# A decoder layer on one core: the downward expert products of batches 2 and 3 in three single-pass parts

### What is the reference?

```python
x1 = silu(einsum('td,ehd->teh', xf, w_gate))
x3 = einsum('td,ehd->teh', xf, w_up)
expert_out = einsum('teh,edh->ted', x1 * x3, w_down)
routed = einsum('te,ted->td', comb, expert_out)
shared = silu(xf @ sh_gate.T) * (xf @ sh_up.T) @ sh_down.T
x = layernorm(x + routed + sgate * shared)
```

### What was edited?

The weighted hidden products of the first four pairs of batches 2 and 3 stay in the ring: GpSimd writes them in place. ScalarE rounds each to an fp32r high part, VectorE subtracts it and writes the low part; the same is done once for the downward weights of those pairs. TensorE then forms each of these downward products as high x high, high x low and low x high. The fifth pair stays fp32. The new tiles lie where tiles of earlier stages lay, which is where the new waits on earlier work come from. The first expert loop that has the new work is that of batch 2.

```diff
         wqkv = place_qkv[:].rearrange("p (k f) -> p k f", k=KC)
         wout = sb("wout", [P, KC, C])
         bout = sb("bout", [P, C])
+        with nc.sbuf_tensor("wd_high", [P, NF, C], F32R) as wd_high:
+            pass
         place_gu = sb("wgu_expo_silu", [P, 2 * NF * C])
         wg_nat = place_gu[:, 0:NF * C].rearrange("p (f c) -> p f c", f=NF)
         wu_nat = place_gu[:, NF * C:2 * NF * C].rearrange("p (f c) -> p f c", f=NF)
+        with nc.sbuf_tensor("hid_high", [P, NF, S], F32R) as hid_high:
+            pass
         place_d = sb("wd_hid", [P, NF * C])
         wd_nat = place_d[:].rearrange("p (k f h) -> p k f h", k=KC, f=NF)
         gw_nat = sb("gw_nat", [NW, C])
...
         inv3 = sb("inv3", [P, 3])
         cexp = sb("cexp", [P, 1])
+        with nc.sbuf_tensor("hid_low", [P, NF, S], F32R) as hid_low:
+            pass
         qs = sb("qs", [P, 3, 2 * S])
         qm = sb("qm", [P, 3, 2 * S])
         k8 = sb("k8", [P, KC, S], BF16)
...
         wghigh, wuhigh, wglow, wulow = (m[:, i * KC * NF * P:(i + 1) * KC * NF * P].rearrange("p (k f h) -> p k f h", k=KC, f=NF)
                                         for m in (whigh, wlow) for i in range(2))
         x2high = sb("x2high", [P, KC, S], F32R)
+        with nc.sbuf_tensor("wd_low", [P, NF, C], F32R) as wd_low:
+            pass
         wdT = sb("wdT", [P, NF, C])
         gwT = sb("gwT", [P, KC, NW])
         x2T = sb("x2T", [P, 2, KC, S])
...
         rarg_done, rtanh_done, comb_done = sem("router_arg_done"), sem("router_tanh_done"), sem("comb_done")
         comb_written, cb_done = sem("comb_written"), sem("cb_done")
         silu_done, hid_done = sem("silu_done"), sem("hid_done")
+        hid_high_done, hid_low_done = sem("hidden_high_done"), sem("hidden_low_done")
+        wd_high_done, wd_low_done = sem("down_weights_high_done"), sem("down_weights_low_done")
         yo_done, out_done = sem("yo_done"), [sem(f"out_done{i}") for i in range(2)]
         dve_step = sem("dve_step")
         NP2 = NF // 2
+        PARTED = NP2 - 1
+        highs_after = (((), (), (), (0, 1), (2, 3)), ((), (), (), (0, 1, 2), (3,)))
+        lows_after = (((), (), (), (0,), (2,)), ((), (), (), (0, 1, 2), (3,)))
         cuts_s = (0, 2, 4, 6, 7, 9, 11, 13, 14, 16, 16)
         assert len(cuts_s) == 2 * NP2 + 1 and cuts_s[-1] == NSF
         block = es.enter_context(nc.Block())
...
                 if f == 0:
                     pool.wait_ge(cb_done, 16 * (b + 1))
-                    if b >= 1:
-                        full(pool, ("y", b - 1, QT - 1))
-                    else:
-                        full(pool, ("wt", NWT - 1))
-                        full(pool, ("wt", NWT - 2))
+                if b == 0 and f == 0:
+                    full(pool, ("wt", NWT - 1))
+                    full(pool, ("wt", NWT - 2))
+                elif f == (PARTED if b >= SPLIT else 0):
+                    full(pool, ("y", b - 1, QT - 1))
                 n = b * NP2 + f
                 read_out(pool, ("u", b, f))
                 weight = cb[:, 2 * f:2 * f + 2, :] if 2 * f < NE else cb[:, NE:NE + 1, :].broadcast_to((P, 2, S))
-                pool.tensor_tensor(hid[:, 2 * f:2 * f + 2, :], hid1[:, n % RING, :, :], weight, ALU.mult).then_inc(hid_done, 1)
+                dst = hid1[:, n % RING, :, :] if b >= SPLIT and f < PARTED else hid[:, 2 * f:2 * f + 2, :]
+                pool.tensor_tensor(dst, hid1[:, n % RING, :, :], weight, ALU.mult).then_inc(hid_done, 1)
             on_grid(0, 0)
             on_grid(1, 1)
...
                         act.wait_ge(scaled[kind], B)
                 act.activation(whigh[:, n * 512:(n + 1) * 512], place_t[:, n * 512:(n + 1) * 512],
                                ACT.Copy).then_inc(whigh_done, 1)
+
+            def high_hidden(b, f):
+
+                act.wait_ge(hid_done, b * NP2 + f + 1)
+                if f == 0:
+                    full(act, ("y", b - 1, QT - 1))
+                act.copy(hid_high[:, 2 * f:2 * f + 2, :], hid1[:, (b * NP2 + f) % RING, :, :]).then_inc(hid_high_done, 1)
+
+            def high_down_weights(f):
+
+                if f == 0:
+                    full(act, ("av", B - 1, 1))
+                act.copy(wd_high[:, 2 * f:2 * f + 2, :], wdT[:, 2 * f:2 * f + 2, :]).then_inc(wd_high_done, 1)
             def silus(b, f):
                 n = b * NP2 + f
...
                         for n in range(NWG * (f - 1) // (NP2 - 1), NWG * f // (NP2 - 1)):
                             high_weights(n)
                     silus(b, f)
+                    if b == SPLIT and f < NP2 - 1:
+                        for n in ((0, 1), (2,), (3,))[f - 1]:
+                            high_down_weights(n)
+                    if b >= SPLIT:
+                        for n in highs_after[b - SPLIT][f]:
+                            high_hidden(b, n)
                     if b >= 1 and f <= QT:
                         norm_out(b - 1, f - 1)
                     if b + 2 == B and f == 1:
...
                 dve.wait_ge(xhigh_done, b - SPLIT + 1)
                 dve.tensor_tensor(x2low[:, :, :], x2T[:, b % 2, :, :], x2high[:, :, :].bitcast(F32),
                                   ALU.subtract).then_inc(xlow_done, 1)
+
+            def hidden_low(b, f):
+
+                dve.wait_ge(hid_high_done, (b - SPLIT) * PARTED + f + 1)
+                if b == SPLIT and f == 0:
+                    dve.wait_ge(quantized[1], B)
+                    dve.wait_ge(quantized[2], B)
+                    dve.wait_ge(q_staged, B - 2)
+                part = slice(2 * f, 2 * f + 2)
+                dve.tensor_tensor(hid_low[:, part, :], hid1[:, (b * NP2 + f) % RING, :, :], hid_high[:, part, :].bitcast(F32),
+                                  ALU.subtract).then_inc(hid_low_done, 1)
+
+            def down_weights_low(f):
+
+                dve.wait_ge(wd_high_done, f + 1)
+                if f == 0:
+                    full(dve, ("y", SPLIT - 1, QT - 1))
+                part = slice(2 * f, 2 * f + 2)
+                dve.tensor_tensor(wd_low[:, part, :], wdT[:, part, :], wd_high[:, part, :].bitcast(F32),
+                                  ALU.subtract).then_inc(wd_low_done, 1)
             def hidden(b, f):
                 n = b * NP2 + f
...
                     residual1(b)
                 adjacency_sum(b)
                 residual2(b)
+                if not nxt:
+                    hidden_low(b - 1, 3)
                 if nxt:
                     topk_rounds(b + 1, cuts[1], cuts[1] + 1)
                 norm2(b)
...
                         row_maxima(b + 2, cuts_s[2 * f], cuts_s[2 * f + 1])
                         if f == 2 or f == 4:
                             split_maxima(b + 2, f // 4)
+                    if b == SPLIT and f >= 2:
+                        for n in ((0, 1), (2,), (3,))[f - 2]:
+                            down_weights_low(n)
                     hidden(b, f)
+                    if b >= SPLIT:
+                        for n in lows_after[b - SPLIT][f]:
+                            hidden_low(b, n)
                     if second:
                         row_maxima(b + 2, cuts_s[2 * f + 1], cuts_s[2 * f + 2])
                     elif nxt and f == 0:
...
                         adjacency(b + 1)
                     elif nxt and f == 3:
                         residual1(b + 1)
+                        hidden_low(b, 1)
                     if second and f + 1 < NP2:
                         topk_rounds(b + 1, cuts[2] + f, cuts[2] + f + 1)
             for t in range(QT):
...
                 if b == 0 and t == 0 and first == 0:
                     read_out(pe, ("wt", NWT - 1))
                     read_out(pe, ("wt", NWT - 2))
+                if b == SPLIT and t == 0 and first == 0:
+                    pe.wait_ge(wd_low_done, PARTED)
                 for f in range(first, last):
+                    parted = b >= SPLIT and f < 2 * PARTED
                     if t == 0 and f % 2 == 0:
-                        pe.wait_ge(hid_done, NP2 * b + f // 2 + 1)
-                    ins = pe.matmul(dst[:, 0:C], hid[:, f, t * P:(t + 1) * P], wdT[:, f, :],
-                                    start=(f == 0), stop=(f == NF - 1))
+                        if parted:
+                            pe.wait_ge(hid_low_done, PARTED * (b - SPLIT) + f // 2 + 1)
+                        else:
+                            pe.wait_ge(hid_done, NP2 * b + f // 2 + 1)
+                    tokens = slice(t * P, (t + 1) * P)
+                    if parted:
+                        terms = [(a[:, f, tokens], w[:, f, :])
+                                 for a, w in ((hid_high, wd_high), (hid_high, wd_low), (hid_low, wd_high))]
+                    else:
+                        terms = [(hid[:, f, tokens], wdT[:, f, :])]
+                    for n, (a, w) in enumerate(terms):
+                        ins = pe.matmul(dst[:, 0:C], a, w, start=(f == 0 and n == 0),
+                                        stop=(f == NF - 1 and n == len(terms) - 1))
```

### Where does the old version spend its time?

How to read it: one execution, slowest core, us unless ns; L and a number is a source line. 1 busy time by engine, 2 the same in 40 slices (tenths; PEclk the granted TensorE clock), 3 DMA queues, 4 the chain that set the end, 5 groups by cost and what they waited for, 6 DMA issues and landing times.

```text
span 240.8 us, 4046 instructions
## 1 busy us (share of the span) xinstructions
PE 218.0 (91%) x1362; PEld 158.8 (66%) x1370; DVE 185.4 (77%) x568; ACT 120.3 (50%) x213; POOL 94.2 (39%) x99
## 2 busy tenths in 40 slices
PE   7999997879877779999899999998998999999991
PEld 2554674735444247878565777776566999889980
DVE  5299689999699892999989679999986778572123
ACT  2454366889788814015877356369554220213100
POOL 8400037648036404152461244349552065121621
PEclk9999999999999976999999999999999999999999
DMA  4799100000000100500001033000000500007001
GB/s 139 250 353 281 60 8 14 23 0 3 0 3 0 34 16 2 197 0 0 4 16 34 0 93 149 3 0 1 3 0 2 219 23 1 0 4 241 3 0 44
DMA packets 12207, 13.39 MB, mean 56 GB/s; under 512 B 2445, under 2 KB 11418, under 8 KB 11674
## 3 DMA queue, kind: packets, MB, share of 16 engines
q1 hardware_dynamic: 12186, 13.13, 17.3%
HBM read 11.18 MB, written 1.09 MB: 51 GB/s over the span
## 4 chain that ended last, share of the span: by engine, by line
PE 70%; DVE 17%; ACT 6%; issue 5%; another core or an unknown queue 1%; POOL 1%; POOLq 0%; DVEq 0%; ACTq 0%
PE MU L1275 13%; PE MG L1275 13%; DVE negm L870 5%; PE MU L1288 4%; PE AV L1232 4%; PE MG L1288 4%; PE SA L1198 3%; PE AV L1112 3%; PE SA L1288 3%; PE ST L1217 3%; ACT wgu_expo_silu L611 2%; PE MG L1147 2%; PE AV L1257 2%; PE MU L1147 2%; DVE top L790 2%
## 5 line engine op out<-in xcount | busy, mean ns | idle before, releaser
L870 DVE TENSOR_REDUCE negm<-SA 128x2 f32<-128x512 f32 x64 | 41.0, 684 | 7.1 <-remote 6.8
L611 ACT ACTIVATE wgu_expo_silu<-ST,cexp 128x512 f32<-128x512 f32 x64 | 39.8, 685 | 8.5 <-PE ST L1217 8.5
L470 POOL TENSOR_TENSOR wd_hid<-hid,cb 128x512 f32<-128x512 f32 x20 | 25.6, 1296 | 46.1 <-DMA cb<-comb_dram 26.7
L639 ACT ACTIVATE wgu_expo_silu<-MG 128x512 f32<-128x512 f32 x20 | 12.0, 598 | 46.8 <-PE MG L1275 46.8
L417 POOL TENSOR_TENSOR qs<-qs,qm 128x512 f32<-128x512 f32 x11 | 14.0, 1272 | 53.3 <-DVE qm L841 48.3
L1217 PE MATMUL ST<-qx,kmask 128*128 128x256 bf16 x128 | 22.8, 275 | 8.5 <-ACT wgu_expo_silu L611 6.5
L790 DVE MAX8 top<-work 128x8 f32<-128x256 f32 x72 | 26.8, 413 | 0.0
L948 DVE TENSOR_TENSOR hid<-MU,wgu_expo_silu 128x512 f32<-128x512 f32 x20 | 13.8, 689 | 16.3 <-PE MU L1275 14.1
L447 POOL TENSOR_TENSOR rstd<-vare,halfneg 128x2 f32<-128x2 f32 (+1 forms) x16 | 10.2, 640 | 39.6 <-DVE vare L895 39.5
L795 DVE MATCH_REPLACE8 work<-top,work 128x256 f32<-128x256 f32 x64 | 25.7, 409 | 0.0
L1217 PEld LDWEIGHTS ST<-qx,kmask 128*128 128x128 bf16 x128 | 9.9, 97 | 21.4 <-ACT wgu_expo_silu L611 15.0
(11 more groups left out here) (208 smaller groups left out, 477.2 us busy)
## 6 DMA issues: line engine op xcount, KB each, us to landing
cb<-comb_dram SPq DMA_DIRECT2D x4, 1152.0 KB, 5.7
x_sb<-in_x_dram SPq DMA_DIRECT2D x2, 512.0 KB, 5.2
wgu_expo_silu<-in_L_ffn_w_gate_dram SPq DMA_DIRECT2D x1, 1024.0 KB, 8.6
wgu_expo_silu<-in_L_ffn_w_up_dram SPq DMA_DIRECT2D x1, 1024.0 KB, 7.3
wd_hid<-in_L_ffn_w_down_dram SPq DMA_DIRECT2D x2, 512.0 KB, 5.5
out_dram<-yo SPq DMA_DIRECT2D x8, 128.0 KB, 1.7
wqkv_avT_attn<-in_L_attn_W_qkv_dram SPq DMA_DIRECT2D x1, 512.0 KB, 5.0
kmask<-k SPq DMA_DIRECT2D x32, 16.0 KB, 1.8
```

What stands on the lines that cost most here:

```text
L470: pool.tensor_tensor(hid[:, 2 * f:2 * f + 2, :], hid1[:, n % RING, :, :], weight, ALU.mult).then_inc(hid_done, 1)
L611: release(act.activation(expo[:, h % ER, :, :], src[:, :].rearrange("p (t s) -> p t s", t=QT), ACT.Exp, scale=cexp[:, 0:1]), ("st", b, h))
L870: release(dve.tensor_reduce(negm[:, t, h:h + 2], src[:, :].rearrange("p (h s) -> p h s", h=2), AX.X, ALU.max, negate=True), ("s", b, i))
```

### How long did it take before?

| | |
|---|---|
| median of 3 runs | 240.29 us (238.73 to 242.64) |
| profiled execution | 242.54 us, span 240.8 us, granted clock 0.986 |
| TensorE (PE) busy | 218.0 us, 91% of the span |
| VectorE (DVE) busy | 185.4 us, 77% |
| ScalarE (ACT) busy | 120.3 us, 50% |
| GpSimd (POOL) busy | 94.2 us, 39% |
| chain that ended last | PE 70%, DVE 17%, ACT 6%, issue 5% |

### What was predicted before the run?

The prediction took TensorE to bound the last 40 us, with VectorE's chain to the last batch's x2 close beside it. It summed 240.3 + 4.6 + 0.3 = 245.2 us, range 242.6 to 248.6.

### What happened to the run time?

Run time went up by 3.6%.

| | before | after |
|---|---|---|
| median | 240.65 us (238.73 to 242.64, 4 runs) | 249.99 us (247.32 to 251.13, 4 runs) |
| profiled execution, span | 242.54 us, 240.8 us | 247.32 us, 245.5 us |
| mean granted clock of the profiled execution | 0.986 | 0.981 |
| TensorE (PE) busy | 218.0 us, 91% | 216.9 us, 88% |
| VectorE (DVE) busy | 185.4 us, 77% | 194.2 us, 79% |

The ratio is 1.0362, 95% interval 1.029 to 1.0435: slower. TensorE has a little less work, and VectorE's share of the chain rose by 7 points while TensorE's fell by 8.

What follows compares the result with a forecast made beforehand.

Steps and rivals of the forecast that it cites:

- The first term: Batch 2's downward products wait for VectorE's late low part: +4.6 us before the last x2 is transposed.
- The second term: Last batch's downward products: a 1.5 us stall for the first low part against 1.1 to 1.3 us saved, about +0.3 us.

### Why was the prediction right in direction and too low?

The prediction expected 245.2 us, 4.9 us more than before, in a range of 242.6 to 248.6 us. The kernel became 9.3 us slower and lies above that range.

**Main cause.** The change made the kernel slower (240.65 to 249.99 us, ratio 1.0362) because TensorE waits for low parts that VectorE writes late: 2.0 and 1.8 us in batch 2's downward products, 1.9 us in batch 3's. With those waits taken away and every part still written, the kernel took 242.54 us against 239.78 us for the kernel before, and by the traces 5.8 of 7.4 us were gone. With the cheaper products alone and no parts written, it took 240.88 us against 240.59 us. So the three products are not the loss, and of the added work itself only VectorE's delay of the last x2 remains, 2.38 us.

**The products are cheaper, as forecast.** The prediction priced three parts at 0.35 us against 0.43 us for one fp32 product. The last stretch of twelve products shows it: 34 records in 4.47 us after the change (ten products in parts, two fp32), where 24 fp32 records took 5.19 us before. The Trainium skill, "FP8 and Floating Point Precision", section "TensorE Precision Notes", says that a true fp32 product takes four passes of the array. The rows agree only nearly: three passes cost 0.35 / 0.43 = 0.82 of the fp32 product, not 0.75.

**The first term held: +4.6 us forecast, +4.73 us measured,** from batch 2's router weights to the transposition of the last x2 (the input of the last batch's expert products). The prediction followed VectorE's order. Five added operations fall behind the third hidden product, the residual chain slips by 2.4 us, the last low part is written in the gap ahead of x2, and TensorE still has 3.3 us of products to do then. In the traces that chain ends 2.35 us later and the products behind that part take 3.62 us. When that one low part was moved ahead of the residual, the last x2 was transposed 1.30 us sooner, so VectorE's order did hold TensorE up there.

The 2.4 us came out partly by luck. Before the change VectorE's residual operation (pre) ran beside GpSimd's weighing and was long:

```profile
203.20 1.92 DVE L925 SCALAR_TENSOR_TENSOR pre<-pre,rstd,adjs 128x256 f32<-128x256 f32 x2
```

After it, two weight parts and one low part (1.25 us) were long instead:

```profile
191.67 2.05 DVE L992 TENSOR_TENSOR wd_low<-wdT,wd_high 128x512 fp32r<-128x512 f32 x2
...
203.65 1.22 DVE L958 SCALAR_TENSOR_TENSOR pre<-pre,rstd,adjs 128x256 f32<-128x256 f32 x2
```

The adjacency sum ahead of the residual began 3.05 us later, not 2.4 us, and the residual operation gave 0.70 us back. The prediction also counted eleven added VectorE operations and eight products ahead of the last part; the traces have twelve (568 operations before, 580 after) and six. Neither count enters its sum.

**The second term failed: +0.3 us forecast, +2.65 us measured,** from the last x2 to the last batch's first residual sum. The prediction set a wait of 1.5 us in the last batch against 1.1 to 1.3 us saved by cheaper products, and left the lowered clock behind such a wait out of its sum, though it named it at 2 to 3 us.

- The wait was 1.9 us. The low part ran beside GpSimd's weighing of the hidden products and held the chain for 0.94 us instead of 0.60 us.
- The granted clock fell to 0.50, its lower level, just behind the wait. The first pair's products took 1.96 us against 1.73 us for the dearer fp32 ones, the twelve gate records behind them 2.56 us against 1.42 us, and the up records 1.50 us against 1.41 us. Only the products after that gained, 0.72 us. The sum is 1.91 + 0.23 + 1.14 + 0.09 - 0.72 = 2.65 us.
- The saving was smaller. In the two runs whose cheaper products waited for no part, this stretch was only 0.76 and 0.78 us shorter than before.

With TensorE kept busy in the waits by products that go nowhere, the gate records took 1.42 us again and this stretch was 1.6 us shorter, with every part as late as it was. In batch 2 the fall cost nothing in the profiled run, since a wait followed it; with parts in batch 2 alone, the fall came after that wait and cost 1.6 us more (25 records in 5.21 us instead of 3.62 us).

The Trainium skill, "TensorE: Matmul & The Clock Gate", section "What's actually happening", says that a gate grants the clock by how busy the engine has been recently, and that where the transition lands varies from run to run. These traces agree as far as they go: the same wait of 2.0 us was followed by a clock of 0.51 within a microsecond in one kernel and by none in another, where the clock stayed at 1.00 until 206 us.

**What is not settled.** The traces account for 4.73 + 2.65 = 7.4 us, and the medians differ by 9.3 us (interval of the ratio: 7.0 to 10.5 us of 240.65 us). The remaining 1.9 us lies ahead of these stretches or in executions without a trace. In the profiled runs the router weights of batch 2 came anywhere from 181.17 to 184.96 us, behind work that the change doesn't touch: the start varied by about a microsecond, and a fall of the clock between 72 and 96 us was there in some and not in others. The profiled execution of the changed kernel had no such fall, took 247.32 us at a mean clock of 0.981 and was its fastest; the other three took 249.73 to 251.13 us at 0.966 to 0.974. The profiled execution of the kernel before had one, worth about 7 us at half speed by its windows. An estimate from these numbers: with that fall added, the changed kernel's profiled execution would come to a mean clock of 0.967 and some 250.7 us, like the other three. So early falls may be the rest, but whether the change makes them likelier, or chance did, wasn't shown.

### What carries over to other kernels?

When work moves from TensorE to helpers, price the helpers' place in their own order, not their busy share: VectorE was at 77% and the twelve added operations still made TensorE wait 5.7 us, to save at most 2.5 us. Before trusting such a trade, run the cheaper products on operands that are ready anyway: this gives the most that can be gained, here about 1 us by the trace. Count every new idle stretch of TensorE twice, once for itself and once for the half-speed products that may follow it; in batch 2 of the changed kernel's trace that second cost was nothing, since the fall was over before another wait ended.

### What did the runs show of the hardware that was not expected?

VectorE operations with both inputs in SBUF can stretch beside GpSimd. All low parts of the changed kernel (durations in ns, minimum, median, maximum):

```profile
L983 DVE TENSOR_TENSOR hid_low<-hid,hid_high x8: 673/684/1767, 197.5 to 235.0; 128x512 fp32r<-128x512 f32 x8
```

Eight equal operations took 0.67 to 1.77 us. The long ones (from 201.76, 227.03 and 227.96 us) lie beside GpSimd's weighing, in its timeline of the same kernel:

```profile
201.18 1.29 POOL L484 TENSOR_TENSOR hid<-hid,cb 128x512 f32<-128x512 f32 x1
202.43 1.76 POOL L484 TENSOR_TENSOR wd_hid<-hid,cb 128x512 f32<-128x512 f32 x1
...
223.71 5.47 POOL L484 TENSOR_TENSOR hid<-hid,cb 128x512 f32<-128x512 f32 x4 [5.79 <-DMA cb<-comb_dram]
```

GpSimd's own operation stretched too, to 1.76 us from 1.29 us. Not every overlap stretches VectorE: the last low part, from 234.95 us, kept 0.68 us, and there the weighing beside it took 1.63 us. The hidden product, which reads one input from PSUM, kept its 0.69 us beside the same GpSimd work (at 226.42 us). The Trainium skill, "GPSIMD Engine Reference", section "1. Specifications", says that GpSimd shares its SBUF interfaces with VectorE and contends with instructions that have two SBUF inputs; the trace agrees.

The kernel's time differs by about 1.5% with the granted clock: executions of the unchanged kernel at a mean clock of 0.999 took 238.65 to 238.95 us, and those at 0.986 took 242.28 to 242.55 us.
